# The last head's masked sum: from a second matmul to one more accumulating transfer

### Which function is being tuned?

```python
sim1 = jnp.einsum('bthd,hkd->bthk', q[..., 0, :], keys[:, :, 0, :])   # 32 keys
sim2 = jnp.einsum('bthd,hkd->bthk', q[..., 1, :], keys[:, :, 1, :])   # 32 keys
...
fs, pk = jax.lax.top_k(all_sc, K)              # the best 8 of the pair sums
fi = jnp.take_along_axis(all_idx, pk, axis=-1)
wd = expert_down[fi]
wu = expert_up[fi]
hidden = jax.nn.gelu(jnp.einsum('btd,bthkd->bthk', xn, wd), approximate=False)
hidden = hidden * jax.nn.relu(fs)
return jnp.einsum('bthk,bthkd->btd', hidden, wu)
```

### Which lines change?

The last unit is added by a transfer too (7 for each tile), tile 1's coefficients are turned by eight transposes in place of sixteen matmuls, and the waits are counted anew: a buffer of `m` is free for the next batch when the last addition from it has landed.

```diff
-ADDS = (PH - 1, PH - 2)
+ADDS = PH - 1
...
-            n_ = 16 * (i * ADDS[t] + n)
-            if not isinstance(i, int) or n_ > 0:
+            n_ = 16 * (i * ADDS + n)
+            if n_ > 0:
                 e.wait_ge(head_added[t], n_)
...
                 for u in range(UNITS):
                     t, h = u // PH, u % PH
-                    if h == 0 or u == UNITS - 1:
+                    if h == 0:
                         continue
                     pool.wait_ge(s.l0_mask, i * UNITS + (u + 1))
                     if h > 1:
...
             def l0_turn_coef_1(a):
 
-                heads_added(pe, 1, a, ADDS[1])
-                pe.wait_ge(s.l0_mask, a * UNITS + UNITS)
+                heads_added(pe, 1, a, ADDS)
                 for c in range(EC // 2):
                     for h in range(2):
                         e = 2 * c + h
-                        o = bank[c_bank[c]][:, (h * TB + 1) * P:(h * TB + 2) * P]
-                        mm(o, coef[:, 1, e * P:(e + 1) * P], ident, start=True, stop=False, skip_group_check=True)
-                        ins = mm(o, m[:, (UNITS - 1) % RING, e * P:(e + 1) * P], ident, start=False, stop=True,
-                                 skip_group_check=True)
+                        ins = pe.transpose(bank[c_bank[c]][:, (h * TB + 1) * P:(h * TB + 2) * P],
+                                           coef[:, 1, e * P:(e + 1) * P], ident)
                     ins.then_inc(s.l0_cT_ps, 1)
...
-                    elif u % RING == (UNITS - 1) % RING:
-                        since(v, s.l0_cT_ps, i, 5, 5)
-                    elif not isinstance(i, int) or i:
-                        heads_added(v, 1, i, 0)
+                    elif i:
+                        w = max(w for w in range(UNITS) if w % RING == u % RING)
+                        heads_added(v, w // PH, i - 1, w % PH)
```

More of the change, by code:

```diff
@@ L587, in l0_turn_coef_0 @@
             def l0_turn_coef_0(m_, f, a, q):
-                heads_added(pe, 0, m_, ADDS[0])
+                heads_added(pe, 0, m_, ADDS)
                 if f is not None:
```

### What did one profiled run look like?

The page is one execution under the profiler, slowest core; times in us unless marked ns, Lnnn a source line. Parts: engine busy times, 40 slices in busy tenths (PEclk is TensorE's granted clock), DMA queues, the critical chain, the costliest instruction groups (busy, mean ns, idle before and its releaser), DMA issues.

```text
span 1497.1 us, 20828 instructions
## 1 busy us (share of the span) xinstructions
PE 1127.0 (75%) x6472; PEld 691.9 (46%) x6473; DVE 1250.6 (84%) x3504; ACT 487.2 (33%) x1205; POOL 288.2 (19%) x332
## 2 busy tenths in 40 slices
PE   2615377787979687878787877777777968798896
PEld 1314254545445444444353535454545444444785
DVE  2887999999999999999999999999999998551453
ACT  1212224251515151524242333424241514032443
POOL 2011111111111111111111111111111111034575
PEclk9657578796969696969697878888796978587999
DMA  9354444444444444445454444454544445321332
GB/s 333 87 112 92 90 94 85 94 84 94 88 95 88 92 90 96 91 88 102 89 97 88 94 88 88 85 98 85 100 81 96 85 88 110 78 59 44 47 49 29
DMA packets 63645, 137.46 MB, mean 92 GB/s; under 512 B 7297, under 2 KB 33441, under 8 KB 63425
## 3 DMA queue, kind: packets, MB, share of 16 engines
q0 software_dynamic: 38416, 121.14, 41.9%
q1 hardware_dynamic: 22848, 13.33, 3.2%
q10 hardware_dynamic: 2288, 1.85, 0.4%
HBM read 16.22 MB, written 11.48 MB: 19 GB/s over the span
## 4 chain that ended last, share of the span: by engine, by line
DVE 36%; PE 28%; issue 12%; ACT 5%; DMA 5%; POOL 4%; POOLq 0%; DVEq 0%; ACTq 0%
DVE g L1068 11%; DVE m L1084 5%; DMA coef<-m 5%; PE bank L499 4%; DVE top L1033 3%; POOL out_dram L386 3%; PE bank L460 3%; PE bank L459 3%; ACT split L760 3%; PE bank L537 2%; PE bank L482 2%; DVE best L1040 2%; PE bank L545 2%; PE bank L432 2%; PE bank L481 2%
## 5 line engine op out<-in xcount | busy, mean ns | idle before, releaser
L361 POOL DMA_DIRECT2D coef<-m x208 | 178.4, 858 | 1087.3 <-DMA coef<-m 554.1
L1068 DVE TENSOR_TENSOR g<-sims 128x1024 f32<-128x1024 f32 x256 | 311.4, 1216 | 2.3 <-ACT sims L760 0.9
L1084 DVE SCALAR_TENSOR_TENSOR m<-g,tau 128x1024 f32<-128x1024 f32 x224 | 287.8, 1285 | 18.6 <-DMA coef<-m 10.9
L459 PE MATMUL bank<-mask_q,ident_b 128*128 128x256 bf16 x256 | 97.7, 382 | 137.7 <-DVE smax L1155 104.4
L872 ACT ACTIVATE pT<-bank 128x384 f32<-128x384 f32 x256 | 123.4, 488 | 179.6 <-PE bank L487 179.5
L499 PE MATMUL bank<-pT,vaug 128*32 128x256 f32 x512 | 161.2, 397 | 13.2 <-ACT pT L872 13.2
L459 PEld LDWEIGHTS bank<-mask_q,ident_b 128*128 128x128 bf16 x256 | 27.2, 106 | 207.5 <-DVE smax L1155 149.5
L1154 DVE TENSOR_REDUCE smax<-bank 128x1 f32<-128x256 f32 x256 | 107.4, 419 | 14.8 <-PE bank L461 3.8
L500 PE MATMUL bank<-pT,vaug 128*32 128x128 f32 x512 | 99.5, 277 | 0.0
L460 PE MATMUL bank<-KT,QT 48*128 48x256 bf16 x256 | 96.9, 378 | 0.0
L611 PE MATMUL bank<-cst,coef 128*128 128x128 f32 x256 | 64.1, 341 | 28.6 <-DMA coef<-m 28.5
(11 more groups left out here) (201 smaller groups left out, 2270.0 us busy)
## 6 DMA issues: line engine op xcount, KB each, us to landing
coef<-m POOLq DMA_DIRECT2D x208, 512.0 KB, 4.5
w_sb<-in_L_ffn_w POOLq DMA_DIRECT2D x2, 2048.0 KB, 19.0
xs<-xsorted SPq DMA_DIRECT2D x39, 65.0 KB
xsorted<-hid POOLq DMA_DIRECT2D x5, 455.0 KB, 8.9
xn1rows<-xn SPq DMA_DIRECT2D x16, 128.0 KB, 3.3
out_dram<-xall SPq DMA_DIRECT2D x16, 128.0 KB, 3.8
xall<-in_L_attn_hidden_states SPq DMA_DIRECT2D x3, 640.0 KB, 29.6
coef<-in_shape_constants SPq DMA_DIRECT2D x1, 1024.0 KB, 9.3
```

The lines of the kernel that those rows point to most:

```text
L361: pool.dma_start(coef[:, t, :], m[:, u % RING, :], accum_op=ALU.add).then_inc(head_added[t], 16)
L459: mm(b[:, 128:384], ident_b[:], mask_q[:], start=True, stop=False, skip_group_check=True)
L1068: tt(gu.rearrange("p (a b) -> p a b", a=NKEYS), bc(sm[:, h, 0, :], 2, NKEYS), bc(sm[:, h, 1, :], 1, NKEYS), ALU.add).then_inc(s.l0_own, 1)
L1084: stt(dst, gu, tau[:, u:u + 1], gu, ALU.is_ge, ALU.mult).then_inc(s.l0_mask, 1)
```

### What were the times without the change?

| | before |
|---|---|
| median of 3 runs | 1503.83 us (1500.88 to 1504.03) |
| profiled execution: its time, span | 1499.09 us, 1497.1 us |
| VectorE (DVE) busy | 1250.6 us, 84% |
| TensorE (PE) busy | 1127.0 us, 75% |
| GpSimd (POOL) busy | 288.2 us, 19% |
| chain that ended last | DVE 36%, PE 28%, issue 12%, ACT 5%, DMA 5%, POOL 4% |
| accumulating transfers `coef<-m` | 208, 512 KB each, 4.5 us to landing |
| queue of these transfers | 41.9% of 16 DMA engines |

### Did it help?

The edit cost 1.2% of the run time.

The kernel after takes 1518.39 us (median, 1516.07 to 1531.79) against 1503.93 us before (1500.88 to 1506.29): ratio 1.012, 95% interval 1.0089 to 1.015. It became slower by about 15 us. The profiled execution took 1520.64 us, with a span of 1518.6 us.

What follows compares the result with a forecast made beforehand. VectorE was taken to bound the kernel (1250.6 of 1497.1 us busy). Boundaries add 18.5 us and the last batch 5.0, less about 4 for missing matmuls and 4 for waits: net +15 to +16, 1519 us, range 1508 to 1531.

Steps and rivals of the forecast that it cites:

- a chain that is already late: At the batch boundary, head 6's addition is issued 5.05 us behind the one before and lands 4.53 us later; head 7's must follow.
- five boundaries at 2.1 us: Five of fifteen boundaries like the first: weighing can start at 753.8 instead of 751.68, a new VectorE wait of 2.1 us.
- ten at 0.8 us: Ten of fifteen boundaries like the second: weighing starts near 830.75 instead of 829.99, 0.8 us late.
- 4 us that the faster turning gives back: Before weighing, VectorE waits 11.2 us in all for TensorE's turns; faster turning was to return about 4 us.
- hold the clock low into the expert sums: TensorE's longer idle stretch may keep its clock lower into the expert sums, which have about 2 us of slack; the upper end.
- a full link (5.0 us): After the last batch, where the additions are pure chain, the added link costs 5.0 us on top.
- took 4 us off for the missing matmuls: After the last batch, about 4 us go with the missing matmuls.
- the forecast's price of about 0.2 us: In tile 1's turning, eight of sixteen fp32 matmuls per batch go, about 0.2 us each at the slow clock.
- its 15.5: Over the whole kernel, the forecast's net of its terms, given there as +15 to +16 us.

### Why was the prediction right, and where its terms were off?

**The cause.** The forecast was 1519 us, 15 to 16 us slower, because one more link joins a chain that is already late. The time went up by about 15 us, from 1503.9 to 1518.4 us, and for that reason: the last head's sum became one more link in a chain of accumulating transfers that TensorE waits out before it turns the second tile. A link takes 5.03 us from issue to issue, since GpSimd issues each only when the one before has landed. With the transfer made at the same point of the queue but added elsewhere, so that TensorE did not wait for it, the kernel took 1501.7 us, against 1503.1 us for the kernel before beside it. With the transposes alone and no transfer (the last head left out) it took 1491.75 us. With two links it took 1609.28 us. So it is neither the traffic nor the missing matmuls but the landing. The link, with all that follows from it, is worth 1518.4 - 1491.8 = 27 us, and the cheaper turning takes 11 us off it (1491.75 against 1503.1 us).

The Trainium skill, "DMA: Bandwidth & Descriptors", section "Two DMAs through the same engine are not ordered", says that a dependent transfer has to wait for the first one's completion semaphore before it is issued, even on the same queue. This kernel does wait so, and its trace shows the price, 5.03 us from issue to issue for transfers that land in 4.5 us; no run here leaves the wait out.

**Why most of a link hides.** A round is VectorE's sixteen heads of one batch; it ends with the threshold instruction (`tau`). Behind that VectorE masks two heads of the next batch, and then it weighs the batch before: this is a boundary. The forecast let only 2.1 or 0.8 us of a 5 us link reach a boundary. In the kernel before, weighing started 5.18 us after the start of the threshold instruction at fourteen of the fifteen boundaries, straight behind the two heads:

```profile
824.81 0.17 DVE L1048 TENSOR_SCALAR tau<-best 128x16 f32<-128x16 f32 x1
...
829.99 2.48 DVE L1089 TENSOR_TENSOR hid<-bank,hid 128x512 f32<-128x512 f32 x4
```

In the kernel after it started 5.9 to 6.4 us after it from the third boundary on, so about 1 us of the link was left over. A second link found no slack, and the wait at a boundary grew from 0.65 to 5.48 us.

**The boundaries: the sum held, its parts did not.** The forecast took five boundaries at 2.1 us and ten at 0.8 us, 18.5 us, less 4 us that the faster turning gives back of VectorE's waits: 14.5 us. Measured, weighing starts 3.8 and 2.6 us later at the first two boundaries and 0.7 to 1.2 us later at the other thirteen, 17.5 us in sum, and ends 12.8 us later in sum, since the faster turning gives 4.7 us back. The 2.1 us boundary was one where, in the kernel before, head 6's addition had been issued late in its round (3.1 us ahead of the threshold instruction, 4.4 us in the neighbouring round); this was read as a kind of boundary that would stay. In the kernel after, the same boundary has that issue 4.25 us ahead of its threshold instruction (at 755.70) and weighs only 0.85 us later than before:

```profile
751.45 0.86 POOL L361 DMA_DIRECT2D coef<-m  x1 [4.25 <-DMA coef<-m]
...
761.73 2.48 DVE L1085 TENSOR_TENSOR hid<-bank,hid 128x512 f32<-128x512 f32 x4 [0.77 <-PE bank L609]
```

Five boundaries had so late an issue before (3.3 us ahead or less), and only the first two kept it. That these two cost more than was thought, and made up for most of what the other three did not cost, is luck. Why the late issues went was not followed.

**A term that the forecast did not have.** Between the second threshold instruction and the last lie fourteen rounds. They grew by 17.0 us, of which the later end of the weighing explains 11.9 us (the fifteenth boundary lies behind them). The other 5 us come from four rounds that are 1.3 us longer each, where TensorE starts the next heads at a clock that stays low. The windows of such a round, and of the next one, from 20 us after the threshold instruction (6 us each; after the busy times of five engines follow the granted clock, the DMA share and GB/s):

```profile
775.70:781.70 6.00, 6.00 (x21) 2.97 (x20) 5.82 (x8) 2.94 (x5) 0.86 (x1) 0.52 0.61 124
```

```profile
856.17:862.17 6.00, 6.00 (x26) 2.82 (x25) 5.86 (x10) 3.34 (x6) 0.86 (x1) 0.72 0.56 114
```

TensorE is busy all through both, but at a mean granted clock of 0.52 in one (nearly all of it the 1.2 GHz level, against 2.4 GHz) and 0.72 in the other. Ahead of them it had stood idle for 2.87 and 2.12 us while VectorE computed the norm. VectorE's first instruction behind its wait for ScalarE's `split` starts 40.54 us after the threshold instruction in the first and 39.07 us in the second. What decides which round gets the long low stretch stays open. In this kernel the four long rounds are those with the longest idle time there (2.9 to 3.2 us, against 2.1 to 2.7 in the others), but the kernel before idles 3.1 to 4.2 us there in every round and has none. The wait for the landing is not needed for it either: with the transfer made and not waited for, three rounds in which weighing started on time took 79.1 to 79.2 us against 78.2 to 78.3 us for others, again with TensorE slow at this place (four transposes in 1.12 us, 0.66 us in the others). With the gap before the turn filled with matmuls the kernel still had such rounds and took 1525.96 us.

**The clock where it was expected to hurt did not.** The forecast feared that TensorE's wait would hold the clock low into the expert sums. It did: these took 4.4 to 5.3 us, where they took 3.81 us in most rounds of the kernel before. But in both kernels VectorE reads their result 7.3 us after it starts to weigh, wherever it weighs without a pause, so the slack took it up, as the forecast said it might.

**The last batch.** Its additions have nothing to hide behind: the forecast put a full link (5.0 us) on it and took 4 us off for the missing matmuls. Here are the start of the turn and the last weighing in the kernel before, then the last link, the turn and the weighing in the kernel after:

```profile
1289.98 0.80 PE L611 MATMUL bank<-cst,coef 128*128 128x128 f32 x2 [1.10 <-DMA coef<-m]
...
1296.31 0.69 DVE L1089 TENSOR_TENSOR hid<-bank,hid 128x512 f32<-128x512 f32 x1 [0.20 <-PE bank L612]
```

```profile
1302.96 0.86 POOL L361 DMA_DIRECT2D coef<-m  x1 [4.59 <-DMA coef<-m]
1307.97 0.86 POOL L361 DMA_DIRECT2D coef<-m  x1 [4.16 <-DMA coef<-m]
1312.52 1.97 PE L609 MATMUL bank<-cst,coef 128*128 128x128 f32 x8 [6.00 <-DMA coef<-m]
1313.25 2.48 DVE L1085 TENSOR_TENSOR hid<-bank,hid 128x512 f32<-128x512 f32 x4 [7.86 <-PE bank L609]
```

In the kernel before, the landing came 72.4 us after the last threshold instruction and the weighing ended 79.4 us after it; now these are 79.2 and 82.4 us. The landing is 6.8 us later and the cheaper turning gives back 3.8, so 3.0 us are left; 0.9 of them come from the fifteenth boundary, and 2.2 us are the last batch's own, where the forecast had 1. The 4 us taken off came out, but not from the forecast's price of about 0.2 us for each of eight matmuls at the slow clock, which would make 1.6 us: sixteen matmuls go, at 0.43 us each at the low clock and 0.22 us at the high one, and eight transposes come.

**Net.** The two profiled spans lie 21.5 us apart. The terms that the forecast had make 12.8 + 2.2 = 15.0 us of it, against its 15.5; the slow starts of TensorE make 5; 2.8 us lie behind the last weighing, where the run with the transposes alone and no added link was as long, and 1.3 us were gained before the first boundary. The medians lie only 14.5 us apart: the profiled execution of the kernel before (1499.09 us) was faster than all four behind its median, and how many slow starts the other executions of the kernel after had is not known. So the forecast was right in its mechanism and in its sum, but that 1519 us met 1518.4 us this closely is partly luck.

### What carries over to other kernels?

Transfers that add into the same tile, each issued when the one before has landed, count as a chain of landings; look where its last landing falls against the engine that needs the sum. Most of one more link may hide behind other work of that engine, and the next may cost its full length, here 5 us. An engine that adds the last operand itself takes a link out of the chain, and that can be worth more than the instructions it costs: here 27 us against 11. To tell a wait from its traffic, send the same transfer where nobody waits for it.

### What did the runs show of the hardware?

- The transpose of a 128 x 128 fp32 block shows in the trace as one matmul row, and eight take 1.97 us at the low clock and 1.04 us at the high one. A matmul of such a block by the identity shows as two rows, 0.43 us from one matmul to the next at the low clock and 0.22 us at the high one. In place of 32 rows per batch the kernel after has 8.
- The mean granted clock of the core rose from 0.774 to 0.811 with the filler, without any gain in time: from the second boundary on the turn and the expert sums ran at the high clock, but VectorE had slack there, and the low stretches of the long rounds stayed (0.50 to 0.52 in the four that were read).
- An accumulating transfer of 512 KB lands in 4.5 us (median) whether the run has 208 or 224 of them; the sixteen more moved nothing that could be measured until someone waited for them.
